# Pairs 0 to 2 reordered: x of pair 1 in three loads, identities of W on VectorE, T2 and T3 and the last chunk in halves

## The chip, the core and the metric

The kernel runs on one core of one Trainium2 chip. The metric is the time of one execution on the device in microseconds (us); of several runs the median counts. The work is spread over TensorE (PE, matmuls), VectorE (DVE), ScalarE (ACT), GpSimd (POOL) and SyncE (SP), which issues most transfers (DMAs). ACT issues some of them.

## The reference

```python
def _L0(x, conditions, weights):                 # x (128, 128, 1024), weights (200, 128, 128)
    return jnp.einsum('bct,bcd->bdt', x, weights[conditions])
def _L1(x, W, A, Bm, scalings, adapter_idx):     # W (1024, 1024), A (8, 16, 1024), Bm (8, 1024, 16)
    H = jnp.einsum('btd,od->bto', x, W)
    xa = jnp.einsum('btd,brd->btr', x, A[adapter_idx])
    delta = jnp.einsum('btr,bor->bto', xa, Bm[adapter_idx]) * scalings[adapter_idx][:, None, None]
    return H + delta
x = x + _L0(x, cond, cond_weights)
x = x + _L1(x, W, A, Bm, scalings, adapter)
```

Everything is float32. For each of the 128 batches, a 128 x 1024 matrix, this is (I + Wc^T) X (I + W^T + low rank): Wc is picked for the batch out of 200, the low-rank part out of 8 adapters.

## The kernel before

The two residuals are folded in as identities. `add_eye` adds one to the diagonal of W^T, `wc_eye` to that of Wc. The right factor is applied first, and Wc last, in the `final` matmuls.

Two batches make a pair, so there are 64 pairs (NP). The x of a pair is seen as 2 x 2 blocks of 128 x 512: row 1 is the first batch (a11, a12), row 2 the second (a21, a22). W^T + I is 2 x 2 blocks of 512 x 512 (B11, B12, B21, B22, in `arena`). A Strassen-Winograd scheme makes a pair out of seven block products. It needs four sums of x blocks (`left_sum`, `left_sums`: s1 to s4) and four sums of B blocks (`right_sum`: T1, T2, T3, N4), which are made once, in place: T2 overwrites T1, and N4 overwrites T2, so each waits until the one before is cast.

A float32 matmul is three passes in float32r: hi by hi, hi by lo, lo by hi. ACT casts the high part (`x_high`, `w_high`), DVE subtracts it to leave the low part (`x_low`, `w_low`). A product is 4 k-steps of 3 passes, 12 matmuls 128 x 512 (L370). The four result blocks of a pair are Z11, Z22, Z12, Z21. Each goes through `z_sum` (DVE, not for Z21), `z_high` (ACT), `z_low` (DVE), `final` (3 matmuls, L405 to L407), `out_copy` (DVE or ACT) and a store (SP).

The low-rank part: `xa_product` makes x A on PE, `xa_high` and `xa_low` split it into `xa_t`, and `low_rank` adds `xa_t` times `b_sel` to the sums. `b_sel` is picked from `b_scratch`, in DRAM, into which six transfers write the scaled B parts at the start. `b_sel[0]` is loaded by SP (`load_b`), and for pair 0 `b_sel[1]` by ACT (`load_b1`), in four transfers of 128 KB each.

Pair 0 (`first_pair`) is computed without the scheme, while W still lands. Then come `pair_1`, `even_pair(2, first=True)` and `odd_pair(3)`, and a loop over two pairs a turn. From pair 2 on, every even pair does one of its seven products by the scheme on a smaller scale (`small_product`, `y_low`, `small_sum`). Its results are gathered by `add_p1_p6` and `add_p6`, which count `p2_added`, and by `keep_p5` and `keep_p4`. From pair 3 on POOL makes the `left_sums`, one pair ahead, and from pair 2 on `wc_low`. Before that DVE does both itself.

Nothing schedules this: the order on each engine is the one in its block (`@block.sync`, `tensor`, `scalar`, `vector`, `gpsimd`), and engines wait for one another by counting semaphores. An engine's block is a strict queue: what waits holds up all that is behind it.

## Time and profile before

| | |
|---|---|
| median of 3 runs | 1528.87 us (1528.53 to 1529.13) |
| profiled execution | 1529.39 us, its span 1527.6 us |
| PE busy | 1518.5 us, 99% of the span |
| DVE / ACT / POOL busy | 942.3 (62%) / 682.7 (45%) / 548.0 us (36%) |
| granted PE clock | 0.9 or more of full speed in all 40 slices |
| DMA | 233.05 MB, 153 GB/s on average |

The busy shares are averages over 1527.6 us, nearly all of it the loop. Row by row the profile gives the start of each instruction, its length, and in brackets how long its engine had been idle and what released it. A matmul's end is modelled: it is listed with 0.39 us, but the next one follows 0.23 us behind it.

### The profile page before, as it was taken

The page shows a single profiled execution, that of the slowest core. Times are in us where ns is not written, and L with a number is a line of the kernel's source. Part 1 is how long each engine was busy: PE and PEld are TensorE (multiplying, and loading weights), DVE is VectorE, ACT ScalarE, POOL GpSimd, SP SyncE. Part 2 cuts the span into 40 slices and gives each one's busy share as a digit, 9 for nine tenths or more (in the row PEclk, how much of TensorE's full clock was granted, in tenths as well). Part 3 has the DMA queues.
Part 4 walks back from the last instruction along what each step waited for, and adds up shares of the span by engine and source line. Part 5 has one row for each costly group of instructions (what it writes and reads, how often), then busy time and mean ns, then how long its engine had stood idle before and what let it go on. Part 6 is the DMA issues. An engine that isn't in the chain of part 4 may idle for free.

```text
span 1527.6 us, 31852 instructions
## 1 busy us (share of the span) xinstructions
PE 1518.5 (99%) x9049; PEld 1274.7 (83%) x9049; DVE 942.3 (62%) x1472; ACT 682.7 (45%) x1393; POOL 548.0 (36%) x568
## 2 busy tenths in 40 slices
PE   9999999999999999999999999999999999999998
...
GB/s 296 142 184 149 127 155 171 144 162 111 171 157 141 178 123 149 151 161 165 138 133 149 177 144 157 115 165 164 141 173 117 160 151 148 171 131 140 151 155 86
DMA packets 119382, 233.05 MB, mean 153 GB/s; under 512 B 17859, under 2 KB 50629, under 8 KB 119365
## 3 DMA queue, kind: packets, MB, share of 16 engines
...
q10 hardware_dynamic: 768, 1.57, 0.3%
...
q14 instruction: 11, 0.08, 0.0%
...
## 4 chain that ended last, share of the span: by engine, by line
PE 95%; DVE 2%; DMA 1%; issue 0%; SPq 0%; ACT 0%; DVEq 0%; ACTq 0%
PE a_ps L370 44%; PE b_ps L370 22%; PE d_ps L381 6%; PE c_ps L381 4%; PE xa_ps L390 4%; PE out_ps L405 4%; PE out_ps L407 4%; PE out_ps L406 4%; PE a_ps L397 2%; PE b_ps L397 1%; PE c_ps L397 1%; DMA arena<-w_t_dram 1%; DMA b_scratch<-x_lo 0%; DMA b_sel<-b_scratch 0%; DVE x_lo L978 0%
## 5 line engine op out<-in xcount | busy, mean ns | idle before, releaser
L370 PE MATMUL a_ps<-w_parts,x_hi 128*128 128x512 f32 x2016 | 621.3, 389 | 0.0
L370 PEld LDWEIGHTS a_ps<-w_parts,x_hi 128*128 128x128 f32 x2016 | 378.4, 188 | 77.0 <-issue 0.4
L370 PE MATMUL a_ps<-w_parts,x_lo 128*128 128x512 f32 x1008 | 392.3, 389 | 0.0
L370 PE MATMUL b_ps<-w_parts,x_hi 128*128 128x512 f32 x1008 | 311.2, 390 | 0.0
L978 DVE TENSOR_TENSOR x_lo<-x_sum,x_hi 128x512 fp32r<-128x512 f32 x252 | 173.7, 689 | 155.3 <-ACT x_hi L691 155.3
L370 PEld LDWEIGHTS a_ps<-w_parts,x_lo 128*128 128x128 f32 x1008 | 189.2, 188 | 39.9
L370 PEld LDWEIGHTS b_ps<-w_parts,x_hi 128*128 128x128 f32 x1008 | 187.1, 188 | 37.4 <-issue 0.2
L978 DVE TENSOR_TENSOR x_lo<-x_raw,x_hi 128x512 fp32r<-128x512 f32 x127 | 89.1, 702 | 173.7 <-ACT x_hi L691 173.7
L370 PE MATMUL b_ps<-w_parts,x_lo 128*128 128x512 f32 x504 | 196.1, 389 | 0.0
L691 ACT CAST x_hi<-x_sum 128x512 fp32r<-128x512 f32 x252 | 156.4, 621 | 76.0 <-PE a_ps L370 58.5
L1300 POOL TENSOR_TENSOR wc_raw<-wc_raw,ident 128x128 f32<-128x128 f32 x124 | 56.1, 473 | 338.6 <-DMA wc_raw<-cond_w_dram 338.6
L691 ACT CAST x_hi<-x_raw 128x512 fp32r<-128x512 f32 x127 | 79.9, 629 | 173.6 <-PE a_ps L370 173.6
L1271 POOL TENSOR_TENSOR x_sum<-x_raw 128x512 f32<-128x512 f32 x61 | 79.0, 1295 | 199.2 <-DVE x_lo L978 199.2
L1274 POOL TENSOR_TENSOR x_sum<-x_raw,x_sum 128x512 f32<-128x512 f32 x61 | 78.6, 1289 | 190.2 <-DVE x_lo L978 190.2
L1267 POOL TENSOR_TENSOR x_sum<-x_raw 128x512 f32<-128x512 f32 x61 | 80.0, 1311 | 173.9 <-DVE x_lo L978 172.0
L740 ACT CAST z_parts<-m 128x512 fp32r<-128x512 f32 x128 | 79.6, 622 | 98.9 <-DVE m L1043 98.9
L1101 DVE COPY out_b<-out_ps 128x512 f32<-128x512 f32 x126 | 86.1, 683 | 49.2 <-PE out_ps L407 49.2
L370 PEld LDWEIGHTS b_ps<-w_parts,x_lo 128*128 128x128 f32 x504 | 94.6, 188 | 19.9
L1050 DVE TENSOR_TENSOR z_parts<-m,z_parts 128x512 fp32r<-128x512 f32 x128 | 88.2, 690 | 35.8 <-ACT z_parts L740 35.5
L760 ACT COPY m<-b_ps 128x512 f32<-128x512 f32 x63 | 37.1, 589 | 162.2 <-PE b_ps L370 162.2
L1269 POOL TENSOR_TENSOR x_sum<-x_sum,x_raw 128x512 f32<-128x512 f32 x61 | 103.5, 1697 | 4.8
L405 PE MATMUL out_ps<-z_parts,wc_hi 128*128 128x512 f32 x256 | 100.2, 391 | 1.7 <-DVE z_parts L1050 1.7
...
## 6 DMA issues: line engine op xcount, KB each, us to landing
...
out_dram<-out_a SPq DMA_DIRECT2D x128, 256.0 KB, 2.4
out_dram<-out_b SPq DMA_DIRECT2D x128, 256.0 KB, 4.4
a_sel<-a_t_dram SPq DMA_DIRECT2D x128, 128.0 KB, 4.7
wc_raw<-cond_w_dram SPq DMA_DIRECT2D x128, 64.0 KB, 4.4
...
```

The source lines that it names most:

```text
L370: mm = nc.tensor.matmul(bank[:, :], lhs[home[s]][:, t], w_parts[s][:, v, k, :], start=OPENS[s] and k == 0 and v == 0 and lhs is x_hi, stop ...
L381: mm = nc.tensor.matmul(bank[:, half * QUARTER:(half + 1) * QUARTER], lhs[:, t], right[:, v, k, :], start=opens and k == 0 and v == 0 and ...
L405: nc.tensor.matmul(o, wc_hi[:, j, :], zh, start=True, stop=False)
L691: nc.scalar.copy(x_hi[home[s]][:, :], left(s, slot)).then_inc(y_hi_ready if s == 3 else x_hi_ready, 1)
L740: nc.scalar.copy(z_parts[c % 2][:, 0, :], src[:, :]).then_inc(z_hi_ready, 1)
L978: nc.vector.tensor_tensor(x_lo[home][:, :], left(s, slot), x_hi[home][:, :].bitcast(F32), ALU.subtract).then_inc(y_lo_ready if s == 3 else ...
L1050: nc.vector.tensor_tensor(z_parts[c % 2][:, 1, :], src[:, :], z_parts[c % 2][:, 0, :].bitcast(F32), ALU.subtract).then_inc(z_lo_ready, 1)
L1101: nc.vector.tensor_copy(out_sb[c], out_ps[c % 2][:, :]).then_inc(out_cross_ready, 1)
L1267: nc.gpsimd.tensor_tensor(s1, a21, a22, ALU.add).then_inc(sum_ready, 1)
L1269: nc.gpsimd.tensor_tensor(s2, s1, a11, ALU.subtract).then_inc(sum_ready, 1)
L1271: nc.gpsimd.tensor_tensor(s3, a11, a21, ALU.subtract).then_inc(sum_ready, 1)
L1274: nc.gpsimd.tensor_tensor(s4, a12, s2, ALU.subtract).then_inc(sum_ready, 1)
```

## The change

It touches pairs 0 to 2 and the last chunk of the last pair. The loop is as before.

- x of pair 1 comes in three loads: the first half of its first batch (256 KB), ahead of SP's wait for `b_scratch`; then the four loads of `b_sel[0]`; then the whole second batch (512 KB) and the second half of the first (256 KB).
- ACT casts that first quarter (`x_high(0, 1)`) ahead of `load_b1`.
- The eight 128 x 128 additions of the identity to B11 and B22 move from POOL to DVE.
- T2, its cast and low part, T3's cast and the cast of N4's parts are made in halves of 128 x 1024.
- DVE's and ACT's order in pairs 0 to 2 is changed in several places, and POOL's `left_sums` of pair 3 wait for `p2_added` 3.
- Of the last chunk, Z21 of the last pair, `z_low`, the finals, the copy and the store are done in two halves of 256 columns. DVE copies the first and SP stores it, ACT copies and stores the second.

```diff
...
+            def load_x1(h):
+                sp.dma_start(x_raw0[:, 0:1, h * HALF:(h + 1) * HALF].rearrange("p b (k c) -> p b k c", k=KH),
+                             x_t[2:3, :, h * KH:(h + 1) * KH, :].rearrange("b p k c -> p b k c")
+                             ).then_inc(x1_loaded[h], 16)
...
-            load_x(1, 0)
+            load_x1(0)
             sp.wait_ge(b_saved, 96)
             load_b(adapters, 0)
+            sp.dma_start(x_raw0[:, 1:2, :], x_t[3:4, :, :, :].rearrange("b p k c -> p b (k c)")
+                         ).then_inc(x_loaded[0], 16)
+            load_x1(1)
...
-            sp.wait_ge(out_cross_ready, 2 * NP)
-            store(B - 1, Z21)
+            sp.wait_ge(last_ready[0], 1)
+            sp.dma_start(out[B - 1:B, :, 0:QUARTER].rearrange("b c t -> (b c) t"), out_sb[Z21][:, 0:QUARTER]
+                         ).then_inc(stored[Z21], 16)
...
             final(NP - 1, Z12)
             pe.wait_ge(out_diag_ready, 2 * NP)
-            final(NP - 1, Z21)
+            for h, bank in enumerate((out_ps[1], d_ps)):
+                pe.wait_ge(z_lo_ready, 4 * NP + h)
+                cols = slice(h * QUARTER, (h + 1) * QUARTER)
+                zh, zl = z_parts[1][:, 0, cols], z_parts[1][:, 1, cols]
+                nc.tensor.matmul(bank[:, 0:QUARTER], wc_hi[:, 1, :], zh, start=True, stop=False)
+                nc.tensor.matmul(bank[:, 0:QUARTER], wc_hi[:, 1, :], zl, start=False, stop=False)
+                nc.tensor.matmul(bank[:, 0:QUARTER], wc_lo[:, 1, :], zh, start=False, stop=True
+                                 ).then_inc(final_done, 1)
...
                 w_high(1, slice(1024 * h, 1024 * (h + 1)))
+            x_high(0, 1, 0, 1, second=True)
             act.wait_ge(idx_loaded, 32)
             load_b1()
             wc_high(0, first=True)
-            x_high(0, 1, 0, 1, second=True)
-            x_high(1, 1, 0, 1, second=True)
-            act.wait_ge(t_ready, 3)
-            w_high(2)
-            act.wait_ge(b_saved, 96)
-            x_high(2, 1, 0, 1, second=True)
+            for h in range(2):
+                act.wait_ge(t_ready, 3 + h)
+                w_high(2, slice(1024 * h, 1024 * (h + 1)))
             z_high(0, Z11, None, first=True)
             z_high(0, Z22, None, first=True)
+            x_high(1, 1, 0, 1, second=True)
+            x_high(2, 1, 0, 1, second=True)
...
                 take_m1(p, bank)
-                x_high(4, p, 1, i)
-                xa_high(p, 0)
+                if first:
+                    xa_high(p, 0)
+                    x_high(4, p, 1, i)
+                else:
+                    x_high(4, p, 1, i)
+                    xa_high(p, 0)
...
-            z_high(NP - 1, Z21, a_ps[1])
+            act.wait_ge(prod_done, 6 * NP - 6)
+            act.wait_ge(final_done, 4 * NP - 2)
+            nc.scalar.copy(z_parts[1][:, 0, :], a_ps[1][:, :]).then_inc(z_hi_ready, 1)
             out_copy(NP - 1, Z22)
+            out_copy(NP - 1, Z12)
+            act.wait_ge(final_done, 4 * NP + 1)
+            act.wait_ge(stored[Z21], 16 * (NP - 1))
+            nc.scalar.copy(out_sb[Z21][:, QUARTER:HALF], d_ps[:, 0:QUARTER]).then_inc(last_ready[1], 1)
+            act.wait_ge(last_ready[1], 1)
+            act.dma_start(out[B - 1:B, :, QUARTER:HALF].rearrange("b c t -> (b c) t"),
+                          out_sb[Z21][:, QUARTER:HALF]).then_inc(stored[Z21], 16)
...
+            def add_eye(quarter, k, landed):
+                eye = quarter[:, k * HALF + k * P:k * HALF + (k + 1) * P]
+                dve.wait_ge(landed, 16)
+                nc.vector.tensor_tensor(eye, eye, ident[:, :], ALU.add).then_inc(eye_added, 1)
...
-            for c in range(3):
-                b_low(c)
+            b_low(0)
+            b_low(1)
+            for k in range(2):
+                add_eye(B22, k, b22_loaded[0])
+            b_low(2)
+            for k in range(2, KH):
+                add_eye(B22, k, b22_loaded[1])
             w_low(5, 7, slice(0, 1024))
             w_low(5, 8, slice(1024, 2048))
             xa_low(0, 0)
+            halves = (slice(0, 1024), slice(1024, 2048))
             dve.wait_ge(b12_loaded, 16)
-            for h in range(2):
-                cols = slice(1024 * h, 1024 * (h + 1))
+            for cols in halves:
                 right_sum(T1[:, cols], B12[:, cols], B11[:, cols])
-            for h in range(2):
-                w_low(1, 9 + h, slice(1024 * h, 1024 * (h + 1)))
-            dve.wait_ge(t_ready, 2)
-            dve.wait_ge(w_lo_ready, 10)
-            right_sum(T2, B22, T1)
+            for h, cols in enumerate(halves):
+                w_low(1, 9 + h, cols)
             wc_eye(0)
-            left_sum(1, 1, 0)
+            for h, cols in enumerate(halves):
+                dve.wait_ge(t_ready, 1 + h)
+                dve.wait_ge(w_lo_ready, 9 + h)
+                right_sum(T2[:, cols], B22[:, cols], T1[:, cols])
+            wc_low(0)
             x_low(0, 1, 0, second=True)
...
-            left_sum(2, 1, 0)
-            wc_low(0)
-            x_low(1, 1, 0, second=True)
+            for h, cols in enumerate(halves):
+                w_low(2, 11 + h, cols)
             z_sum(0, Z11, None, first=True)
             z_sum(0, Z22, d_ps, first=True)
+            left_sum(1, 1, 0)
             z_sum(0, Z12, None, first=True)
-            left_sum(4, 1, 0)
+            left_sum(2, 1, 0)
             z_low(0, Z11, None)
             z_low(0, Z22, None)
+            x_low(1, 1, 0, second=True)
+            right_sum(T3[:, 0:1024], B22[:, 0:1024], B12[:, 0:1024])
+            z_low(0, Z12, None)
+            x_low(2, 1, 0, second=True)
+            right_sum(T3[:, 1024:2048], B22[:, 1024:2048], B12[:, 1024:2048])
+            x_low(3, 1, 0, second=True)
+            z_low(0, Z21, a_ps[0])
+            w_low(4, 13, halves[0])
+            left_sum(4, 1, 0)
+            w_low(4, 14, halves[1])
             left_sum(5, 1, 0)
-            w_low(2, 11)
-            z_low(0, Z12, None)
-            z_low(0, Z21, a_ps[0])
-            x_low(2, 1, 0, second=True)
-            right_sum(T3, B22, B12)
-            x_low(3, 1, 0, second=True)
+            xa_low(1, 1)
+            x_low(4, 1, 0, second=True)
             wc_eye(1)
-            xa_low(1, 1)
-            w_low(4, 12)
-            x_low(4, 1, 0, second=True)
-            dve.wait_ge(t_ready, 3)
-            dve.wait_ge(w_lo_ready, 11)
-            right_sum(N4[:, 0:1024], B21[:, 0:1024], T2[:, 0:1024])
+            for h, cols in enumerate(halves):
+                dve.wait_ge(t_ready, 3 + h)
+                dve.wait_ge(w_lo_ready, 11 + h)
+                right_sum(N4[:, cols], B21[:, cols], T2[:, cols])
             x_low(5, 1, 0, second=True)
-            right_sum(N4[:, 1024:2048], B21[:, 1024:2048], T2[:, 1024:2048])
             z_sum(1, Z11, a_ps[1])
-            w_low(6, 13, slice(0, 1024))
+            w_low(6, 15, halves[0])
             x_low(6, 1, 0, second=True)
+            wc_low(1)
             z_sum(1, Z22, a_ps[1])
-            wc_low(1)
-            w_low(6, 14, slice(1024, 2048))
+            z_low(1, Z11, a_ps[1])
+            w_low(6, 16, halves[1])
+            z_low(1, Z22, a_ps[1])
             left_sum(1, 2, 1)
-            z_low(1, Z11, a_ps[1])
             left_sum(2, 2, 1)
...
                 if first:
+                    xa_low(p, 0)
                     left_sum(4, p, 1)
                     left_sum(5, p, 1)
                 x_low(6, p, 1)
                 out_copy(p - 1, Z12)
                 x_low(4, p, 1)
-                xa_low(p, 0)
+                if not first:
+                    xa_low(p, 0)
                 y_low(S4_, i)
                 y_low(S3_, i)
                 y_low(A22_, i)
-                if first:
-                    out_copy(p - 1, Z21)
-                    x_low(5, p, 1)
-                    add_p1_p6(i)
-                    add_p6(i)
-                else:
-                    add_p1_p6(i)
-                    add_p6(i)
-                    out_copy(p - 1, Z21)
-                    x_low(5, p, 1)
+                add_p1_p6(i)
+                add_p6(i)
+                out_copy(p - 1, Z21)
+                x_low(5, p, 1)
...
-            z_low(NP - 1, Z21, a_ps[1])
-            out_copy(NP - 1, Z12)
-            out_copy(NP - 1, Z21)
+            dve.wait_ge(z_hi_ready, 4 * NP)
+            for h in range(2):
+                cols = slice(h * QUARTER, (h + 1) * QUARTER)
+                nc.vector.tensor_tensor(z_parts[1][:, 1, cols], a_ps[1][:, cols], z_parts[1][:, 0, cols].bitcast(F32),
+                                        ALU.subtract).then_inc(z_lo_ready, 1)
+            dve.wait_ge(final_done, 4 * NP)
+            dve.wait_ge(stored[Z21], 16 * (NP - 1))
+            nc.vector.tensor_copy(out_sb[Z21][:, 0:QUARTER], out_ps[1][:, 0:QUARTER]).then_inc(last_ready[0], 1)
...
                 y_sums(i, first)
+                if first:
+                    pool.wait_ge(p2_added, 3)
                 left_sums(p + 1, 0, i)
...
```

On ACT, at the end of pair 0 (`w_parts1` is T1's cast, `b_sel1` the low-rank factor of pair 0's second batch, `x_raw0` x of pair 1, `x_sum` its left sums), the order before:

```order
L668 CAST w_parts1<-arena 128x1024 [waits t_ready] x2
L787 TENSOR_LOAD adapter_sb [waits idx_loaded]
L787 ISA x2
L790 ISA [waits b_saved]
L790 DMA b_sel1<-b_scratch 32x1024 x4
L779 CAST wc_hi<-wc_raw 128x256 [waits wc_eye_added]
L691 CAST x_hi0<-x_raw0 128x512 [waits x_loaded0]
L691 CAST x_hi1<-x_sum0 128x512 [waits sum_ready]
```

and after:

```order
L692 CAST w_parts1<-arena 128x1024 [waits t_ready] x2
L717 CAST x_hi0<-x_raw0 128x512 [waits x1_loaded0]
L813 TENSOR_LOAD adapter_sb [waits idx_loaded]
L813 ISA x2
L816 ISA [waits b_saved]
L816 DMA b_sel1<-b_scratch 32x1024 x4
L805 CAST wc_hi<-wc_raw 128x256 [waits wc_eye_added]
L692 CAST w_parts2<-arena 128x1024 [waits t_ready] x2
```

The cast of pair 1's first block now stands ahead of the four loads of `b_sel1`, and T2's cast, in halves, ahead of the casts of the left sums.

On DVE, in pair 2 (`x_raw1` is its x, `x_sum2` and `x_sum3` are s3 and s4, `xa_t` the low-rank left factor, `x_lo4` and `x_lo5` hold parts of the small products), the order before:

```order
L984 TENSOR_TENSOR x_lo4<-y_sum,x_hi4 128x256 [waits y_hi_ready] x2
L1077 TENSOR_TENSOR x_sum2<-x_raw1 128x512 [waits x_lo_ready]
L1077 TENSOR_TENSOR x_sum3<-x_raw1,x_sum1 128x512 [waits x_lo_ready,sum_ready]
L978 TENSOR_TENSOR x_lo6<-x_raw1,x_hi6 128x512 [waits x_hi_ready]
L1101 COPY out_b<-out_ps0 128x512 [waits stored2,final_done]
L978 TENSOR_TENSOR x_lo0<-x_sum2,x_hi0 128x512 [waits x_hi_ready]
L1056 TENSOR_TENSOR xa_t0<-xa_ps,xa_t0 64x128 [waits xa_hi_ready]
L1056 TENSOR_TENSOR xa_t1<-xa_ps,xa_t1 64x128 [waits xa_hi_ready]
L984 TENSOR_TENSOR x_lo5<-y_sum,x_hi5 128x256 [waits y_hi_ready] x2
L984 TENSOR_TENSOR y_a22<-x_raw0,y_a22 128x256 [waits y_hi_ready]
L1101 COPY out_b<-out_ps1 128x512 [waits stored3,final_done]
L978 TENSOR_TENSOR x_lo1<-x_sum3,x_hi1 128x512 [waits x_hi_ready]
```

and after:

```order
L1025 TENSOR_TENSOR x_lo4<-y_sum,x_hi4 128x256 [waits y_hi_ready] x2
L1097 TENSOR_TENSOR xa_t0<-xa_ps,xa_t0 64x128 [waits xa_hi_ready]
L1097 TENSOR_TENSOR xa_t1<-xa_ps,xa_t1 64x128 [waits xa_hi_ready]
L1125 TENSOR_TENSOR x_sum2<-x_raw1 128x512 [waits x_lo_ready]
L1125 TENSOR_TENSOR x_sum3<-x_raw1,x_sum1 128x512 [waits x_lo_ready,sum_ready]
L1019 TENSOR_TENSOR x_lo6<-x_raw1,x_hi6 128x512 [waits x_hi_ready]
L1149 COPY out_b<-out_ps0 128x512 [waits stored2,final_done]
L1019 TENSOR_TENSOR x_lo0<-x_sum2,x_hi0 128x512 [waits x_hi_ready]
L1025 TENSOR_TENSOR x_lo5<-y_sum,x_hi5 128x256 [waits y_hi_ready] x2
L1025 TENSOR_TENSOR y_a22<-x_raw0,y_a22 128x256 [waits y_hi_ready]
L1037 TENSOR_TENSOR m1<-d_ps,m1 128x512 [waits m1_ready,small_done]
L1039 TENSOR_TENSOR m1<-d_ps,m1 128x256 [waits p2_added]
```

`xa_low` moved ahead of the two left sums, and the additions into `m1` ahead of the copy of `out_ps1`.

## Rows read from the trace of the kernel before

**Rows 1.** The chain that ended last: start us, us, what.
```profile
17.37 7.06 DMA b_scratch<-x_lo
...
25.96 5.97 DMA b_sel<-b_scratch
...
33.46 2.74 PE a_ps L370 x12
```
**Rows 2.** Busy us (instructions) by stretch; last PE clock, DMA share, GB/s.
```profile
33.00:57.00 24.00, 23.52 (x129) 18.24 (x127) 23.04 (x30) 13.91 (x23) 0.00 (x0) 1.00 0.44 137
57.00:82.00 25.00, 23.32 (x174) 19.46 (x175) 24.74 (x37) 13.84 (x29) 12.68 (x11) 1.00 0.57 167
82.00:113.00 31.00, 31.00 (x145) 25.44 (x148) 18.78 (x29) 14.83 (x30) 12.69 (x15) 1.00 0.63 193
```
**Rows 3.** Timeline of PE: start, us, instruction [idle before <-releaser].
```profile
30.50 0.39 PE L412 MATMUL b_ps<-w_parts,x_hi 128*128 128x512 f32 x1
32.06 0.47 PE L397 MATMUL c_ps<-b_sel,xa_t 128*128 128x512 f32 x1 [1.17 <-DMA b_sel<-b_scratch]
...
57.40 0.47 PE L405 MATMUL out_ps<-z_parts,wc_hi 128*128 128x512 f32 x1 [0.88 <-DVE z_parts L1050]
...
60.41 0.70 PE L370 MATMUL a_ps<-w_parts,x_hi 128*128 128x512 f32 x2
...
75.83 0.47 PE L397 MATMUL a_ps<-b_sel,xa_t 128*128 128x512 f32 x1 [0.64 <-DVE xa_t L1056]
...
80.57 0.47 PE L381 MATMUL d_ps<-t_parts,x_hi 128*128 128x256 f32 x2 [0.61 <-DVE p_b L1004]
```
**Rows 4.** Timelines of SP and ACT (SPq, ACTq: issuing), end of pair 0.
```profile
18.47 0.74 SPq L227 DMA_DIRECT2D x_raw<-x_t_dram  x1
...
24.75 1.78 ACTq L790 DMA_DIRECT2D b_sel<-b_scratch  x4
28.98 0.41 ACT L779 CAST wc_hi<-wc_raw 128x256 fp32r<-128x256 f32 x1 [4.10 <-DVE wc_raw L1090]
```
**Rows 5.** By tile: x of pair 1; ACT's four b_sel; b_sel from 32.8.
```profile
DMA to landing us min/median/max: 9.2/9.2/9.2
...
DMA to landing us min/median/max: 3.7/4.7/6.2
...
DMA to landing us min/median/max: 2.3/2.8/3.0
```
**Rows 6.** Timeline of DVE in pairs 0 to 2.
```profile
28.46 0.49 DVE L1090 TENSOR_TENSOR wc_raw<-wc_raw,ident 128x128 f32<-128x128 f32 x2
...
35.30 1.29 DVE L1050 TENSOR_TENSOR z_parts<-m,z_parts 128x512 fp32r<-128x512 f32 x2
...
48.57 1.22 DVE L957 TENSOR_TENSOR arena<-arena 128x1024 f32<-128x1024 f32 x1
...
59.58 0.69 DVE L978 TENSOR_TENSOR x_lo<-x_raw,x_hi 128x512 fp32r<-128x512 f32 x1
...
70.92 0.68 DVE L1077 TENSOR_TENSOR x_sum<-x_raw 128x512 f32<-128x512 f32 x1
...
80.01 0.41 DVE L1004 TENSOR_TENSOR p_b<-d_ps,p_b 128x256 f32<-128x256 f32 x1
```
**Rows 7.** Timeline of ACT in pair 2.
```profile
72.22 0.25 ACT L772 CAST xa_t<-xa_ps 64x128 fp32r<-64x128 f32 x1
...
75.14 0.59 ACT L764 COPY u<-a_ps 128x512 f32<-128x512 f32 x1
```
**Rows 8.** Timeline of the last chunk.
```profile
1522.55 0.69 DVE L1050 TENSOR_TENSOR z_parts<-a_ps,z_parts 128x512 fp32r<-128x512 f32 x1 [2.08 <-ACT z_parts L740]
...
1523.38 0.47 PE L405 MATMUL out_ps<-z_parts,wc_hi 128*128 128x512 f32 x1 [0.82 <-DVE z_parts L1050]
...
1524.36 0.69 DVE L1101 COPY out_b<-out_ps 128x512 f32<-128x512 f32 x1 [0.52 <-PE out_ps L407]
```
**Rows 9.** By tile: the three stores from 1520 on.
```profile
DMA to landing us min/median/max: 2.0/2.0/2.0
```

More of the change, by code:

```diff
@@ L163, in bass_cond_then_lora @@
         x_loaded = [sem(f"x_loaded{s}") for s in range(2)]
+        x1_loaded = [sem(f"x1_loaded{h}") for h in range(2)]
         wc_loaded = sem("wc_loaded")
@@ L219, in bass_cond_then_lora @@
         out_cross_ready = sem("out_cross_ready")
+        last_ready = [sem(f"last_ready{h}") for h in range(2)]
         block = ctx.enter_context(nc.Block())
@@ L686, in x_high @@
                                             6: 6 * p - 6}[s])
-                if s in (0, 3, 6):
+                if second and s in (0, 3):
+                    act.wait_ge(x1_loaded[s // 3], 16)
+                elif s in (0, 3, 6):
                     act.wait_ge(x_loaded[slot], 16 * nth)
@@ L861, in _ @@
             take_u2(1, a_ps[1])
-            act.wait_ge(t_ready, 5)
-            w_high(6, slice(0, 1024))
-            act.wait_ge(t_ready, 6)
-            w_high(6, slice(1024, 2048))
+            for h in range(2):
+                act.wait_ge(t_ready, 7 + h)
+                w_high(6, slice(1024 * h, 1024 * (h + 1)))
             x_high(6, 1, 0, 1, second=True)
+            z_high(1, Z11, a_ps[1])
             out_copy(0, Z12, first=True)
             out_copy(0, Z21, first=True)
-            z_high(1, Z11, a_ps[1])
             z_high(1, Z22, a_ps[1])
@@ L1070, in left_sum @@
                         dve.wait_ge(b_lo_ready, 3)
-                elif s in (2, 5):
+                if p == 1 and s != 1:
+                    dve.wait_ge(x1_loaded[s // 5], 16)
+                if s in (2, 5):
                     dve.wait_ge(sum_ready, 4 * p - (3 if s == 2 else 2))
@@ L1101, in out_copy @@
                 nc.vector.tensor_copy(out_sb[c], out_ps[c % 2][:, :]).then_inc(out_cross_ready, 1)
+            dve.wait_ge(ident_ready, 1)
+            add_eye(B11, 0, b11_loaded[0])
             x0_low(0)
-            for k in range(KH):
-                w_low(0, k + 1, slice(512 * k, 512 * (k + 1)))
-                if k == 1:
-                    x0_low(1)
+            add_eye(B11, 1, b11_loaded[1])
+            w_low(0, 1, slice(0, 512))
+            add_eye(B11, 2, b11_loaded[2])
+            w_low(0, 2, slice(512, 1024))
+            x0_low(1)
+            add_eye(B11, 3, b11_loaded[3])
+            w_low(0, 3, slice(1024, 1536))
+            w_low(0, 4, slice(1536, 2048))
             x0_low(2)
@@ L1165, in _ @@
             left_sum(1, 2, 1)
-            z_low(1, Z11, a_ps[1])
             left_sum(2, 2, 1)
-            z_low(1, Z22, a_ps[1])
             z_sum(1, Z12, a_ps[1])
@@ L1248, in _ @@
             odd_pair(NP - 1, NP // 2 - 1, last=True)
-            z_low(NP - 1, Z21, a_ps[1])
-            out_copy(NP - 1, Z12)
-            out_copy(NP - 1, Z21)
+            dve.wait_ge(z_hi_ready, 4 * NP)
+            for h in range(2):
+                cols = slice(h * QUARTER, (h + 1) * QUARTER)
[4 more added lines that the diff above has]
+            nc.vector.tensor_copy(out_sb[Z21][:, 0:QUARTER], out_ps[1][:, 0:QUARTER]).then_inc(last_ready[0], 1)
         @block.gpsimd
         def _(pool):
-            def add_eye(quarter, k):
-                eye = quarter[:, k * HALF + k * P:k * HALF + (k + 1) * P]
-                nc.gpsimd.tensor_tensor(eye, eye, ident[:, :], ALU.add).then_inc(eye_added, 1)
             def left_sums(p, slot, nth):
@@ L1312, in _ @@
             pool.wait_ge(ident_ready, 1)
-            for k in range(KH):
-                pool.wait_ge(b11_loaded[k], 16)
-                add_eye(B11, k)
-            for k in range(KH):
-                if k % 2 == 0:
-                    pool.wait_ge(b22_loaded[k // 2], 16)
-                add_eye(B22, k)
             wc_eye(2)
```

21 lines of the change are left out of this document (12 added, 9 removed).

## Prediction

> **What bounds the kernel now.** I read the chain of waits first, then the busy time by stretch, then PE's rows wherever PE had been idle, and for each gap the engine that ended it. The chain is matmuls almost from end to end: twelve take 2.74 us [rows 1], 0.23 us apart, and a listed length of 0.39 [rows 3] runs 0.16 past that pitch. So PE loses the bracketed idle plus 0.16 at each gap. From 82 us PE is busy for 31.00 of 31.00 us [rows 2]. Only the gaps before that and the end after PE's last matmul can be won.
>
> The gaps [rows 3]: 1.33 us at 32.06, where PE waits for `b_sel[0]`; 1.04 at 57.40 and 0.20 at 60.41, for low parts from DVE; 0.80 at 75.83; 0.77 at 80.57. They are 4.1 us together, and smaller ones that are not shown add some 1.5. At 75.83 the row names `xa_t`, but that was made well before; `take_u2` on ACT ended at 75.14 + 0.59 = 75.73 [rows 7], so that is the releaser. Behind the b_sel gap stands a slow load: 5.97 us from its last issue [rows 1], and ACT's four took 3.7 to 6.2 against 2.3 to 3.0 later with idle queues [rows 5]. x of pair 1, 1 MB issued at 18.47, is on the same SP queue ahead of them and took 9.2 us [rows 4, 5]. The DVE gaps come from a full DVE: 23.04 of 24.00 us in 33 to 57, 24.74 of 25.00 in 57 to 82, then only 18.78 of 31.00 [rows 2]. DVE is the bound up to 82 and has slack from there, so what DVE wins is kept until the last of these gaps and then passes to PE.
>
> **The change part by part.**
>
> *x in three loads.* The b_scratch write landed at 17.37 + 7.06 = 24.43 [rows 1], x at 18.47 + 9.16 = 27.63 [rows 4, 5]. So 1 MB took some 3.2 us after the write, a quarter 0.8: the first quarter lands at about 25.2. ACT casts it at once and then issues `b_sel[1]`, four at 0.46 us [rows 4], from about 26.0 to 27.9; before they began at 24.75, so this is a delay of 1.3 us. `b_sel[0]` on SP no longer has 768 KB ahead of it and lands at 28 to 29 in place of 31.93. `b_sel[1]`: the last issue at 27.4, plus between 2.3 and 6.2 [rows 5]. I take 3.8, between the middle and the quiet end, since 768 KB of x run beside it but the other b_sel is nearly in: it lands at 31.2, with 29.7 and 33.6 as ends. PE is free at 30.73 [rows 3]; two low-rank matmuls run, the third waits until 31.2. PE starts pair 1 at about 31.9, where it did at 33.3, five low-rank matmuls after 32.06. That is 1.4 us ahead, but it only counts if DVE keeps up.
>
> *Identities on DVE, T2 in halves.* The trace has no such add on DVE in W. The nearest row is `wc_eye`, two of 128x128 in 0.49 [rows 6], so eight cost at most 2.0 us. Before, DVE waited for POOL's adds through ACT's casts, 1.43 us ahead of the cast of B22. I take the two as even, between 0.5 lost and 1 gained. Then T1, T1's low parts and T2 are over at about 27.7. `wc_high(0)` on ACT stands behind the b_sel issues now: 27.9 to 28.3 where it ran at 28.98 [rows 4]. DVE goes on with `wc_low(0)` at 28.35, and before it stood at `wc_eye(0)`, over at 28.86 [rows 6].
>
> *DVE from there to pair 2.* The list to `x_low(0, 2)`, which starts pair 2 on PE, holds 27 operations of 128x512, two in 1.29 or 0.60 us apart [rows 6], 10 halves of 128x1024 at 1.14 (listed 1.22 with its end) and 1.7 us of small ones: 16.2 + 11.4 + 1.7 = 29.3 us. Before, the same list took from 28.86 to 59.58 + 0.69 = 60.27 [rows 6], 31.4 us, so DVE idled for 2.1 us in it, waiting for casts of whole 128x2048 tiles and late x. Halves let it start on the first while ACT casts the second; I leave 0.4 us of waiting (bounds 0 and 1.2). 28.35 + 29.3 + 0.4 and 0.1 of tail give 58.1, 2.17 us ahead. PE starts pair 2 at 58.24 where it did at 60.41 [rows 3]. PE's own work could be there about 0.5 sooner: 1.4 come from pair 1's start and 1.1 from the gap at 57.40, since DVE now makes `z_low(1, Z11)` some 2 us before PE asks. So DVE decides here.
>
> *Pair 2, first gap.* `take_u2` ended 75.73, which is 4.13 after `left_sum(4, 2)` ended at 71.60 [rows 6, 7]: DVE's left sum, ACT's cast, product 4's chain and ACT's queue. DVE's 2.17 lose 0.61 here, because `xa_low` now comes ahead of the left sum: 70.05. On ACT the two xa casts, 0.28 us apart [rows 7], are out of the way: 70.05 + 4.13 - 0.56 = 73.62, and PE goes on at 73.72 instead of 75.83, 2.11 ahead. PE arrives at 72.86 and still waits 0.86 here.
>
> *Pair 2, second gap.* At 80.57 PE waits for `add_p6`, over at 80.01 + 0.41 [rows 6]. It moves ahead of a copy and a low part (1.2 us) and is at about 74.9; PE asks at 77.6. This gap, 0.77 + 0.08, goes whole: 2.11 + 0.85 = 2.96 us. POOL pays: its left sums of pair 3 start at 74.9 instead of 72.34, and by the pitch of POOL's rows `x_low(2, 3)` ends at 78.8 and Z22's sum at 81.3 against 82.2 when PE needs it, slack 1 us.
>
> *The last chunk.* Before: `z_low` from 1522.55, PE from 1523.38, copy from 1524.36 to 1525.05 [rows 8], the store 2.0 after its issue [rows 9]. In halves the second `z_low` ends within 0.1 of the whole, but PE's last three matmuls are half as wide (0.12 us apart), 0.38 saved. The copy takes 0.41, the half-width row [rows 6], instead of 0.69: 0.3 saved. ACT issues that store behind its own copy, some 0.1 lost. I take 0.55, between 0.3 and 0.85, and nothing for the smaller store. The Trainium skill ("SBUF — State Buffer", section "The DMA setup-cost knee") has a transfer cost some 2 us whatever its size, plus its bytes at 436 GB/s; an estimate by that page is 0.3 us less for 128 KB than for 256. The row of 256 KB in 2.0 us agrees with the fixed part and leaves nothing for the bytes; by the page the sum would be 0.3 larger.
>
> *The sum.* 2.95 + 0.55 = 3.5 us. Against the profiled execution, 1529.39, it is 1525.9; against the median 1528.87, 0.5 lower, 1525.4. I state the median. Run to run this kernel is told from no change at about 0.2%, 3.06 us: faster is below 1525.81.
>
> **The rivals.**
>
> *b_sel[1] late and POOL tight.* ACT's loads share the DMA engines with 768 KB on SP. If they take as long as in this trace's slower half, 4.7 us, `b_sel[1]` lands at 32.1, pair 1 starts 0.9 us later, and so do the DVE sums that need the low-rank results: a gain of 2.6, so 1526.3. For it: both queues were busy when 4.7 was measured. Against it: x and the other b_sel were in those queues then, and now only x. The Trainium skill ("DMA: Bandwidth & Descriptors", section "Queues, rings and completion order") has each engine serve its queues in turn, a packet at a time, which would take half the rate from `b_sel[1]` until x is in. The spread of 3.7 to 6.2 against 2.3 to 3.0 [rows 5] agrees. The same 1526.3 follows if the POOL sums slip by 1 us past their slack. Chance 0.3.
>
> *Every gap closes.* If the 0.86 left at `take_u2` and 1.1 of the smaller waits go as well, the gain is 2.96 + 0.55 + 2.0, 1523.3. It needs DVE to be done with the left sum 1 us sooner than worked out. Chance 0.1.
>
> *DVE re-spends it.* The eight adds (2.0 us) could stay on DVE's path in full, and the new order put a cast wait of 0.45 us in pair 1. Then DVE reaches pair 2 only 0.3 ahead, and with the second gap's 0.85 and the end's 0.55 the gain is 1.7: 1527.2. The change then doesn't do what its order is for. Against it: DVE stands idle ahead of those adds. Chance 0.06.
>
> *Slower.* The quarter of x lands no sooner than x did, 27.63, because it is served with the write ahead of it and the rest of SP's queue; ACT holds `load_b1` until then, issues the last at 29.8, and it takes 6.2: `b_sel[1]` at 36.0. The third low-rank matmul waits for it, and DVE's sums of pair 0 wait for that, so each us past 31.2 costs a us: 4.8 lost of 3.5, 1530.2. It turns slower than before once `b_sel[1]` lands after 34.7. Chance 0.04.
>
> **How the numbers follow.** The forecast has 0.5, its own range 1524.6 to 1526.2. The cases, in order of time: 1523.3 (0.1), 1525.4 (0.5), 1526.3 (0.3), 1527.2 (0.06), 1530.2 (0.04). The forecast's own spread crosses 1525.81, and I count 0.4 of its 0.5 as faster; of the second, spread by 0.7 to either side, 0.06. Faster 0.56, slower 0.04, the same 0.40. The range, 1523.7 to 1527.5, leaves out the slow case, most of the one in which every gap closes, and the tails of the others, under 2 in 10 together.
>
> **What would show it.** Right: the low-rank row of PE at 30.7, at most 0.5 us of gap before the third; pair 2's first product at 58.2; the gap at `take_u2` still there, near 0.9; none before the S3 product; DVE no longer full in 57 to 80; the last store issued by ACT, near 1521.5. Wrong: `b_sel[1]` landing past 32.1, a new PE gap in 82 to 90 behind POOL's left sums, DVE waiting over 1.2 us in pair 1, or the last copy no sooner than before.

## The result: 0.15% slower, and the time spread over 4 us

The changed kernel takes 1531.14 us in the median of 20 executions (1529.10 to 1533.55), the kernel before 1529.14 (1528.28 to 1529.62). The ratio is 1.0015, with a 95% interval of 1.0008 to 1.0021. Forecast were 1525.4 and a range of 1523.7 to 1527.5. The time lies 3.6 us above its upper end, and the change loses 2.0 us where 3.5 were to be won.

The spread is a result too. The kernel before varies by 1.3 us, this one by 4.4, and its executions fall into groups by their mean granted PE clock: at 1.0 four of them, 1529.10 to 1530.21; at 0.999 thirteen, 1530.82 to 1532.40; at 0.998 three, 1533.44 to 1533.55. The profiled execution, 1533.55, is the slowest, so it shows the loss at its largest.

PE's waits in the changed kernel: in us in total, times, the longest.

```profile
PE d_ps L411 <- DMA b_sel<-b_scratch: 4.1, 1, 4.1
PE xa_ps L435 <- POOL ident L1373: 1.5, 1, 1.5
PE a_ps L411 <- issue: 0.8, 1, 0.8
PE a_ps L384 <- DVE x_lo L1019: 0.6, 1, 0.6
PE out_ps L683 <- ACT out_a L777: 0.6, 1, 0.6
PE a_ps L411 <- DVE m L1084: 0.5, 1, 0.5
```

The first line answers to the gap at 32.06 in [rows 3]. It was 1.17 us there, behind `b_sel[0]`; it is 4.1 here, behind `b_sel[1]`, the half that ACT loads. The gaps at 57.40 and 80.57 are gone. The last line is new, the sum of Z22 on DVE, and the gap at the start of pair 2 grew, to 0.64 + 0.16 us at 65.31 from 0.20 at 60.41.

PE's timeline, the same places as in [rows 3]:

```profile
30.88 0.39 PE L411 MATMUL b_ps<-b_sel,xa_t 128*128 128x512 f32 x1
35.34 0.80 PE L411 MATMUL d_ps<-b_sel,xa_t 128*128 128x512 f32 x1 [4.07 <-DMA b_sel<-b_scratch]
35.93 1.05 PE L411 MATMUL a_ps<-b_sel,xa_t 128*128 128x512 f32 x2
36.78 1.05 PE L384 MATMUL a_ps<-w_parts,x_hi 128*128 128x512 f32 x2
...
65.31 0.70 PE L384 MATMUL a_ps<-w_parts,x_hi 128*128 128x512 f32 x2 [0.64 <-DVE x_lo L1019]
...
80.92 0.47 PE L411 MATMUL a_ps<-b_sel,xa_t 128*128 128x512 f32 x1 [0.84 <-issue]
...
90.01 0.50 PE L411 MATMUL a_ps<-b_sel,xa_t 128*128 128x512 f32 x1 [0.50 <-DVE m L1084]
```

The two matmuls at 36.78 are listed with 1.05 us, where two took 0.62 or 0.70 before. The granted clock says why. Busy time by stretch, of the changed kernel, with the clock as the third number from the right; the last three lines answer to [rows 2]:

```profile
32.00:34.00 2.00, 0.00 (x0) 0.00 (x0) 1.02 (x2) 0.62 (x1) 0.00 (x0) 0.87 1.06 236
34.00:35.30 1.30, 0.00 (x0) 0.00 (x0) 0.00 (x0) 0.00 (x0) 0.00 (x0) 0.50 1.16 307
37.00:39.00 2.00, 2.00 (x6) 1.52 (x6) 1.98 (x4) 1.22 (x2) 0.00 (x0) 0.50 0.49 145
39.00:41.00 2.00, 2.00 (x8) 1.53 (x6) 2.00 (x4) 0.62 (x1) 0.00 (x0) 0.67 0.52 158
...
33.00:57.00 24.00, 21.32 (x108) 16.66 (x109) 18.04 (x28) 13.29 (x23) 0.00 (x0) 0.86 0.43 132
57.00:82.00 25.00, 23.53 (x169) 19.36 (x168) 24.56 (x39) 14.78 (x32) 5.85 (x6) 1.00 0.54 156
82.00:113.00 31.00, 30.50 (x143) 25.29 (x142) 20.81 (x30) 12.46 (x25) 15.01 (x14) 1.00 0.61 193
```

While PE stands for `b_sel[1]`, the clock falls to 0.50, the lower of its two levels (1.2 in place of 2.4 GHz), and it stays there for some 5 us after PE has work again. The fifteen matmuls from 35.34 to 41.27 take 5.9 us; at 0.23 us apart they would take 3.4, so 2.5 us go here. The Trainium skill ("TensorE: Matmul & The Clock Gate", section "Part 1: The HAM clock gate") says that an idle array goes to half rate and wins the full rate back only by work; the rows agree, at 0.50. In the kernel before PE's longest wait, once it had begun, was the 1.17 us at 32.06, and its clock was 1.00 in every stretch of [rows 2].

The landing of `b_sel`, by tile, in the changed kernel: ACT's four and SP's four, from issue, min, median, max.

```profile
L816 ACTq DMA_DIRECT2D b_sel<-b_scratch x4: 366/383/384, 26.7 to 28.2; - x4
DMA to landing us min/median/max: 3.5/6.0/7.1
...
DMA to landing us min/median/max: 2.4/2.5/3.3
```

SP's four now land 2.4 to 3.3 us behind their issue (before, the last took 5.97 [rows 1]). ACT's are issued 2.0 us later than before and take up to 7.1 (before, 6.2 [rows 5]). The last lands at 35.29.

### The profile page after: what moved, and what is told of

The parts are those of the page before. It is cut to its first block, busy times and chain, and to the rows that moved or that the text cites. A ratio compares the mean times of both kernels' runs of the same rounds, so it can differ in the third digit from the quotient of the medians.

```text
span 1531.7 us, 31876 instructions
## 1 busy us (share of the span) xinstructions
PE 1520.2 (99%) x9052; PEld 1277.2 (83%) x9052; DVE 944.2 (62%) x1484; ACT 684.4 (45%) x1397; POOL 544.7 (36%) x560
## 4 chain that ended last, share of the span: by engine, by line
PE 94%; DVE 2%; DMA 2%; issue 1%; SPq 0%; ACT 0%; POOL 0%; ACTq 0%; DVEq 0%
PE a_ps L384 44%; PE b_ps L384 22%; PE d_ps L395 6%; PE c_ps L395 4%; PE xa_ps L404 4%; PE out_ps L419 4%; PE out_ps L421 4%; PE out_ps L420 4%; PE a_ps L411 2%; PE b_ps L411 1%; PE c_ps L411 1%; DMA scal<-scalings_dram 1%; DVE x_lo L1019 1%; DMA b_sel<-b_scratch 0%; DMA x_raw<-x_t_dram 0%
## 5 line engine op out<-in xcount | busy, mean ns | idle before, releaser
L1025 DVE TENSOR_TENSOR x_lo<-y_sum,x_hi 128x256 fp32r<-128x256 f32 x124 | 99.4, 840 | 0.9
```

The lines of the kernel that those rows point to most:

```text
L1025: nc.vector.tensor_tensor(lo, y_raw(n), hi.bitcast(F32), ALU.subtract).then_inc(y_lo_ready, 1)
```

## The experiments

Fourteen runs follow, in four groups, each group beside the kernel before on one chip; one of them is the changed kernel again. Times are compared with that neighbour: 1528.95 for the first group, 1528.89 for the second and third, 1529.03 for the last. Against its neighbours the changed kernel is at +2.0 and +2.3.

The 95% interval of a run's ratio to its neighbour is about 1.4 us to either side. By it alone the changed kernel and pe_busy are slower, u2_z_ahead and best_t3 faster, and the other runs can't be told from the kernel before or lie at the edge. Smaller differences of medians are given below as they were measured; where the argument rests on them, rows of the profiles stand beside them, and where none do, the text says so.

**b1_first**: what undoing one order on ACT gives back.

```diff
-            x_high(0, 1, 0, 1, second=True)
             act.wait_ge(idx_loaded, 32)
             load_b1()
+            x_high(0, 1, 0, 1, second=True)
             wc_high(0, first=True)
```

> The changed kernel, with ACT issuing the four loads of b_sel[1] ahead of its cast of the first quarter of x, as before the change. Theory A, the loss is one late load and the half clock behind it: the issues move from 26.8 to 28.2 back to about 25.4 to 26.8, so that x's 768 KB stand behind them and not between them; b_sel[1] lands by 32 instead of 35.3, PE's gap shrinks from 4.1 to about 1 us, the granted clock stays full in 33 to 57, and the time is about 1526. Theory B, DVE is the bound and the late load only covers it: pair 1 starts sooner, the same us come back as waits on DVE further on, and the time stays at 1530 or more.

1528.31 us, -0.64 beside its neighbour: 2.6 better than the changed kernel, from moving one line. PE's wait and, in 33 to 57, its clock:

```profile
PE c_ps L411 <- DMA b_sel<-b_scratch: 0.8, 1, 0.8
...
33.00:57.00 24.00, 23.63 (x130) 18.75 (x130) 23.55 (x35) 15.31 (x26) 0.00 (x0) 1.00 0.55 162
```

The landing and the clock did as theory A has it: the last `b_sel[1]` lands at 31.82, the wait is 0.8 us and the clock 1.00. The wait is now for `b_sel[0]`, whose last load lands at 31.48, and not for `b_sel[1]`. The time did not do so: 1526 was expected, so a second loss remains, of some 2.3 us. It is taken up below.

**x_after_b1**: SP waits for `b_sel[1]` ahead of x's 768 KB.

```diff
+            sp.wait_ge(b_sel_loaded[1], 64)
             sp.dma_start(x_raw0[:, 1:2, :], x_t[3:4, :, :, :].rearrange("b p k c -> p b (k c)")
...
```

> The changed kernel, with SP holding back the other 768 KB of pair 1's x until b_sel[1] has landed. Nothing else on ACT: the issues stay at 26.8 to 28.2. Theory A, with sharing as the cause: the four land 2.3 to 2.8 us behind their issue, the last near 30.8, PE has no gap there and the clock stays full; the second batch of x lands near 34 and DVE's first left sum waits about 1 us for it, so 1526 to 1527. If the late issue was the cause and not the sharing, the last lands past 33 all the same and the time stays above 1529. Theory B: the gap goes and the time stays at 1530 or more.

1530.26 us, +1.3. On the disputed point, late issue or sharing, it is clear. ACT's four loads, by tile:

```profile
L817 ACTq DMA_DIRECT2D b_sel<-b_scratch x4: 375/384/773, 26.2 to 27.6; - x4
DMA to landing us min/median/max: 3.4/3.4/3.5
```

3.4 us each instead of 3.5 to 7.1, the last at 30.98: what SP issues beside them is what slows them. The wait holds back two things, x (768 KB) and, since SP's queue is strict, the two loads of `load_a` (128 KB each) behind it. It is x that counts first: in after_again, below, where `load_a` is issued at 29.87, the second of ACT's four would have been due at 30.0 by the 3.4 us, and it took 5.3. What `load_a` adds to the last two is not told apart. The price of the wait is `load_a` itself. PE's timeline there:

```profile
37.31 1.08 PE L405 MATMUL xa_ps<-x_raw,a_sel 128*32 128x128 f32 x26 [2.54 <-DMA a_sel<-a_t_dram]
```

So the wait moved from `b_sel` to `a_sel`, and with it the half clock: 0.75 on average from 35 to 41. It came later here: the clock is 1.00 until 38.0, 0.7 us after PE goes on, and then 0.50 for 3.4 us.

**pe_busy** and **pe_busy9**: PE is given 16 or 9 matmuls of the identity to do before it waits.

```diff
+                for _ in range(16):      # 9 in pe_busy9
+                    nc.tensor.matmul(xa_ps[:, 0:P], ident[:, :], ident[:, :], start=True, stop=True)
                 pe.wait_ge(b_sel_loaded[1], 64)
```

> The changed kernel, with 16 matmuls of the identity by itself put on PE ahead of its wait for b_sel[1]; they write a part of xa_ps that is not in use then, and nothing reads them. b_sel[1] lands as late as in the changed kernel, near 35.3. If the half clock behind the wait is a part of the loss: the 15 matmuls from 35.3 on take 3.5 us instead of 5.9, and the time falls by about 2 us, to 1529.2. If only the wait counts, since DVE has as much to do behind it: 1531 as in the changed kernel.

> The changed kernel with 9 matmuls of the identity ahead of PE's wait for b_sel[1], over at 33.2 us; nothing reads what they write. b_sel[1] lands between 33.8 and 35.3, so PE stands for 1 to 2 us instead of 3 to 4. If the half clock is a part of the loss, the clock stays full and the time is that of PE's start alone: some 1530.1, about 1 us below the changed kernel, and its executions lie close together. If the wait alone counts: as the changed kernel, 1531.1.

**after_again**: the changed kernel unchanged, beside pe_busy9.

> The changed kernel itself once more, beside pe_busy9 on one chip: 1531.1 by the first measurement, and a second trace of when b_sel[1] lands and of the clock behind it. By the 20 executions first measured, those with a mean granted clock of 1.0 should lie near 1529.6 and those with 0.998 above 1533.

pe_busy took 1530.72 (+1.8), with a full clock; but the 16 matmuls ran until 34.68 while `b_sel[1]` had landed at 33.79, so its time alone can't tell the two apart. Its rows still serve, at full clock: its third low-rank matmul starts at 34.68, 2.53 us behind b1_first's, and its pair 3 at 100.95, 2.52 behind. pe_busy9 took 1529.83 (+0.8; 1529.37 to 1530.10), the changed kernel beside it 1531.32 (+2.3; 1529.72 to 1533.11). The half clock is therefore worth about 1.5 us of the median. Clock in pe_busy9:

```profile
35.00:41.00 6.00, 6.00 (x54) 4.50 (x53) 5.76 (x10) 4.79 (x10) 0.00 (x0) 1.00 0.53 141
```

Two profiled executions show it more sharply, since they differ by 0.3 us in when PE goes on (starts on PE, us):

| PE row | before | b1_first | pe_busy9 | after_again | changed | best_t3 |
|---|---|---|---|---|---|---|
| third low-rank matmul of pair 0 | 32.60 | 32.15 | 33.51 | 33.80 | 35.34 | 32.24 |
| low-rank matmul behind `take_u2`, pair 2 | 75.83 | 75.33 | 76.80 | 79.74 | 80.92 | 73.23 |
| first low-rank matmul of pair 3 | 98.88 | 98.43 | 99.86 | 102.80 | 103.97 | 96.85 |

From pe_busy9 to after_again, 0.29 us become 2.94; from b1_first to pe_busy9, both at full clock, 1.36 become 1.43. So at full clock, here and in pe_busy, PE's late start costs what it is late. Granted clock of after_again, as it waits and after:

```profile
31.00:33.00 2.00, 0.00 (x0) 0.00 (x0) 1.44 (x2) 0.50 (x1) 0.00 (x0) 1.00 1.04 261
33.00:33.80 0.80, 0.00 (x1) 0.00 (x1) 0.00 (x0) 0.12 (x1) 0.00 (x0) 0.50 1.08 287
37.00:39.00 2.00, 2.00 (x6) 1.60 (x5) 2.00 (x4) 1.05 (x2) 0.00 (x0) 0.50 0.76 223
```

**tail_only**: the kernel before with only the last chunk in halves, as in the diff above.

> The kernel before, with only the last chunk in halves. From the sum of the prediction: 0.55 us less (0.3 to 0.85), 1528.6. Rival: the smaller store and the longer way over ACT give it back, 1529.1.

1528.64 us, -0.31, at the lower end of the bounds and too little to be told from nothing by the medians alone. In the profiles the way from ACT's cast to the last landing is 4.70 us instead of 5.14. The halved store that ACT issues, by tile, lands no sooner behind its issue:

```profile
DMA to landing us min/median/max: 2.1/2.1/2.1
```

256 KB took 2.0 [rows 9]. So the fixed part of a transfer is there, some 2 us as the Trainium skill has it ("SBUF — State Buffer", section "The DMA setup-cost knee"), and the 0.3 us less for half the bytes, the prediction's estimate by that page, is not.

**x_held** and **x_first**: on b1_first, x's other 768 KB later (behind `load_a` and a wait for `b_sel[1]`), or earlier (all three loads ahead of `b_sel[0]`).

```diff
-            sp.dma_start(x_raw0[:, 1:2, :], ...)       # behind load_b(adapters, 0)
-            load_x1(1)
...
             load_a(adapters, 1)
+            sp.wait_ge(b_sel_loaded[1], 64)            # x_held
+            sp.dma_start(x_raw0[:, 1:2, :], ...)
+            load_x1(1)
...
             load_x1(0)
+            sp.dma_start(x_raw0[:, 1:2, :], ...)       # x_first
+            load_x1(1)
             sp.wait_ge(b_saved, 96)
```

> The kernel b1_first, with the other 768 KB of x issued behind the a_sel loads and only once b_sel[1] has landed. If x beside them is what makes the b_sel loads land 5 to 6 us behind their issue: the last lands at 30 instead of 31.8, PE's wait of 1 us for them goes, and DVE starts on pair 0's sums 1 us sooner; x lands by 33.5, just in time for the first left sum: 1527.4. If the eight b_sel loads make each other slow, they land at 31.5 all the same: 1528.3.

> The kernel b1_first, with all three loads of x issued ahead of b_sel, at the place of the one load of before. What the three loads with b_sel between them are worth: if they bring b_sel[0] forward to any use, this one is slower by the 0.5 us by which pair 1 starts sooner in b1_first, 1528.8. If DVE decides when pair 2 starts, it is the same: 1528.3.

x_held took 1529.48 (+0.6). The last `b_sel[1]` lands at 31.49 though nothing of x runs beside it: issued together, the eight loads hold up each other, as its second theory has it (only `load_a`'s two run beside the last of them), and x comes too late on top. x_first took 1528.56 (-0.3). So the three loads of x are worth about 0.3 us, once ACT issues first; these are medians alone, and too close to be told from nothing.

**pool_free, u2_z_ahead, best**: on b1_first, the waits that remain in pair 2. pool_free takes out POOL's wait. u2_z_ahead keeps it and has the other two edits; best is pool_free with the first of those.

```diff
-                if first:
-                    pool.wait_ge(p2_added, 3)          # pool_free, best
...
                 if first:
                     xa_high(p, 0)
+                    take_u2(p, bank)
                     x_high(4, p, 1, i)
...
+                if first:
+                    z_sum(p, Z11, bank, i=i)
+                    z_sum(p, Z22, bank)
                 x_low(2, p + 1, 0)
                 x_low(0, p + 1, 0)
```

> The kernel b1_first (1528.31), with POOL's new wait for p2_added 3 taken out, so that it makes the left sums of pair 3 as soon as x lets it, as before the change. In b1_first PE waits 0.66 us late in pair 2 for the sum of Z22, which DVE makes behind two low parts that wait for POOL's sums. Theory A: that wait is POOL's late start, and it goes: 1527.7. Rival: without it POOL and DVE work at the same time earlier, DVE's operations there take 1.2 us instead of 0.7 as they did in the kernel before, and PE waits that much longer before the small products: 1528.3 or more.

> The kernel b1_first, in pair 2 alone with take_u2 put ahead of ACT's cast of s3 (it only needs product 2), and with the sums of Z11 and Z22 ahead of DVE's two low parts of pair 3. If the two waits left in pair 2, 1.0 us for take_u2 and 0.66 for Z22's sum, are the order on ACT and DVE and nothing more: both go, 1526.7. If PE is held by DVE's speed up to there, the first one comes back as a wait for x_low(4) right behind: 1527.6.

> The kernel b1_first with POOL's wait taken out (pool_free, 1527.39) and take_u2 ahead of ACT's cast of s3 in pair 2, which took 1.0 us of waiting away in u2_z_ahead. If the two gains are at different places and add: 1526.4. If the second is only a wait for DVE by another name, PE waits for x_low(4) instead: 1527.2.

pool_free took 1527.39 (-1.5) and u2_z_ahead 1527.27 (-1.6): each takes some 0.9 us away. Together they don't add: best took 1527.47 (-1.4). DVE's timeline shows why. The same two low parts, for the small products, in u2_z_ahead and then in best, there with POOL's rows:

```profile
73.73 0.75 DVE L1025 TENSOR_TENSOR x_lo<-y_sum,x_hi 128x256 fp32r<-128x256 f32 x2
```

```profile
74.78 2.94 DVE L1025 TENSOR_TENSOR x_lo<-y_sum,x_hi 128x256 fp32r<-128x256 f32 x2
...
79.04 0.41 DVE L1045 TENSOR_TENSOR p_b<-d_ps,p_b 128x256 f32<-128x256 f32 x1
...
72.68 1.63 POOL L1330 TENSOR_TENSOR x_sum<-x_raw 128x512 f32<-128x512 f32 x1 [2.71 <-issue]
...
75.98 1.47 POOL L1334 TENSOR_TENSOR x_sum<-x_raw 128x512 f32<-128x512 f32 x1
```

In best POOL makes its left sums from 72.68 to 77.45, beside them, and they take four times as long. The sum that PE waits for comes at 79.45, and the gap of 80.57 in [rows 3] is back, 0.9 us. In the changed kernel POOL waits until 82.27 and it is DVE's next low parts that suffer:

```profile
79.71 0.75 DVE L1025 TENSOR_TENSOR x_lo<-y_sum,x_hi 128x256 fp32r<-128x256 f32 x2
...
85.99 1.06 DVE L1019 TENSOR_TENSOR x_lo<-x_sum,x_hi 128x512 fp32r<-128x512 f32 x1 [1.89 <-ACT x_hi L717]
86.98 1.78 DVE L1019 TENSOR_TENSOR x_lo<-x_raw,x_hi 128x512 fp32r<-128x512 f32 x1
88.68 0.68 DVE L1084 TENSOR_TENSOR m<-c_ps,m 128x512 f32<-128x512 f32 x1
89.28 0.67 DVE L1084 TENSOR_TENSOR m<-a_ps,m 128x512 f32<-128x512 f32 x1
...
82.27 1.29 POOL L1330 TENSOR_TENSOR x_sum<-x_raw 128x512 f32<-128x512 f32 x1 [6.99 <-DVE p_b L1045]
```

The last of DVE's lines is the sum of Z22 for which PE waits at 90.01. POOL's wait only chooses which DVE operations pay. The Trainium skill ("SBUF — State Buffer", section "Who interferes with whom") has a DVE instruction with two SBUF inputs contend with a POOL instruction that reads SBUF; these are such, and 2.94 against 0.75 us agrees, while sums out of PSUM keep their 0.68.

**best_t3**: best, with T3's halves moved on DVE, the first to where DVE stood for the low-rank results.

```diff
+            right_sum(T3[:, 0:1024], B22[:, 0:1024], B12[:, 0:1024])
             z_sum(0, Z11, None, first=True)
...
-            right_sum(T3[:, 0:1024], B22[:, 0:1024], B12[:, 0:1024])
+            right_sum(T3[:, 1024:2048], B22[:, 1024:2048], B12[:, 1024:2048])
             z_low(0, Z12, None)
             x_low(2, 1, 0, second=True)
-            right_sum(T3[:, 1024:2048], B22[:, 1024:2048], B12[:, 1024:2048])
```

> The kernel best, with the first half of T3 on DVE ahead of the sum of Z11 of pair 0 and the second half ahead of its z_low for Z12. DVE waits 0.7 us there for the low-rank results, and this sum needs nothing late. If DVE's standstills in pairs 0 and 1 are what is left of the loss up to pair 2: PE starts pair 2 0.7 us sooner and the time falls by 0.5 to 0.7, 1525.8. If PE is held elsewhere by then: as best, 1526.4.

1526.37 us, -2.5 (1526.16 to 1526.81), the ratio 0.9984 with an interval of 0.9975 to 0.9993. It beats both kernels, and the 1.1 us between it and best, in one group on one chip, is more than the 0.7 expected. DVE's timeline at that place, in b1_first and then in best_t3:

```profile
29.03 2.35 DVE L992 TENSOR_TENSOR w_parts<-arena,w_parts 128x1024 fp32r<-128x1024 f32 x2
32.12 0.69 DVE L1084 TENSOR_TENSOR m<-c_ps,m 128x512 f32<-128x512 f32 x1 [0.73 <-PE c_ps L411]
33.03 0.69 DVE L1084 TENSOR_TENSOR m<-d_ps,m 128x512 f32<-128x512 f32 x1 [0.23 <-PE a_ps L411]
```

```profile
31.53 1.22 DVE L998 TENSOR_TENSOR arena<-arena 128x1024 f32<-128x1024 f32 x1
32.78 0.69 DVE L1084 TENSOR_TENSOR m<-c_ps,m 128x512 f32<-128x512 f32 x1
33.39 0.68 DVE L1084 TENSOR_TENSOR m<-d_ps,m 128x512 f32<-128x512 f32 x1
```

**pair2_before** and **eyes_pool**: what the parts are worth. pair2_before is tail_only with pair 2's order of best, and everything ahead of pair 2 as before the change. eyes_pool is best with the eight identities on POOL again.

```diff
-            dve.wait_ge(landed, 16)                    # eyes_pool: add_eye leaves DVE's block
-            nc.vector.tensor_tensor(eye, eye, ident[:, :], ALU.add).then_inc(eye_added, 1)
+            nc.gpsimd.tensor_tensor(eye, eye, ident[:, :], ALU.add).then_inc(eye_added, 1)
```

> The kernel before, with the last chunk in halves and pair 2's new order on DVE and ACT, take_u2 ahead too and no wait of POOL; pairs 0 and 1 and all loads as before. What the change to pairs 0 and 1 and to the loads is worth: from the waits of the trace of before, 0.88 at take_u2, 0.85 at the small product and 0.3 at the end go, 1526.9, and the rest of best's gain, some 0.5, is the change to pairs 0 and 1. If the new order of pairs 0 and 1 is worth the 2.2 us at pair 2's start that the prediction gave it: best is 2 us faster than this one.

> The kernel best, with the eight identities of W on POOL again as before the change. The prediction took the move to DVE as even, between 0.5 lost and 1 gained: 1526.4, or up to 1527.4 if POOL holds DVE for the 1.4 us that it did in the trace of before.

pair2_before took 1528.05 (-0.8), 1.2 us above what was expected: the gap at `take_u2` went, the one at the small product stayed (0.88 us), for the reason shown by best. Between it and best lie 0.6 us of the medians, so the new order of pairs 0 and 1 with all its loads, with ACT issuing first, is worth about that, not 2 us. eyes_pool took 1527.35 beside best's 1527.47: the move of the identities is even.

## Why the prediction was wrong, step by step

Two steps failed, of about the same weight. The late landing of `b_sel[1]` with the half clock behind it costs 2.6 to 2.9 us, from b1_first to the changed kernel. And without them the change still wins 0.6 us (b1_first) where 3.5 were forecast, because most of what DVE and pair 2 were to win is not there. Two of the prediction's own signs of being wrong came: `b_sel[1]` past 32.1, and a new gap of PE behind POOL's left sums, at 90.01.

**The landing of `b_sel[1]`: the term that was mis-sized.** It was put at 31.2, between 29.7 and 33.6. The last issue was forecast at 27.4 and came at 27.57 in after_again and 28.15 in the changed kernel's profile, its slowest execution; but the 3.8 us behind it were 6.2 and 7.1 (5.9 in pe_busy9). Rows of 2.3 to 6.2 us were there, and I took a value near the quiet end because only 768 KB ran beside it. With those held back it takes 3.4 (x_after_b1). The first rival named this mechanism, but let it cost 0.9 us. At 33.5, with a full clock, pe_busy9 is 1.44 us behind b1_first.

**The half clock: missing altogether.** No case had it, since the trace before has no row of it. 1.5 us of the median and 2.65 in one pair of profiles are its price, and it makes most of the spread: with full clock, in pe_busy and pe_busy9, the executions lie within 0.9 us. The landing makes some of it too, since the changed kernel and after_again, both with the half clock, differ by 1.5 us in when PE goes on and by 1.2 us at pair 3. The rule "each us past 31.2 costs a us" held without it, as the table shows, and failed with it. The slow rival had the right place and sign. Its trigger was wrong: the quarter of x was hardly late (25.79 in the changed kernel; forecast 25.2), the b_sel loads were. Its turning point, 34.7, was wrong too: after_again's `b_sel[1]` lands at 33.75, and it loses. The half clock is not the only reason: pe_busy9 goes on at 33.51 with a full clock and loses 0.8 us, because there were only 0.6 us to lose (b1_first) and not 3.5.

**DVE up to pair 2: 2.17 us forecast, 0.70 measured** in b1_first, where `b_sel[1]` holds nothing up (61.17 for 61.87 at the first `final` in pair 2). DVE began its list there at 28.09 (forecast 28.35; before 28.86) and ended `x_low(0, 2)` at 59.57, so the list took 31.5 us, as long as before (31.4), and all of the 0.70 comes from the earlier start. With the forecast's 29.3 us of work DVE stood for about 2 us in it, above the upper bound of 1.2; that is the 0.4 us of waiting that was mis-sized. The profile brackets 1.2 us of it as idle: the 0.73 and 0.23 shown at best_t3, and 0.26 for a cast. The order had DVE ready for the low-rank results before PE had them: b_sel[0] landed at 31.48 there, and the forecast said 28 to 29. best_t3 wins 1.1 us by giving DVE other work at that point. So the new order took two waits for casts away (0.39 and 0.34 us in the trace of before), and it made the one for the low-rank results longer, 0.73 us where it was 0.40. The rival in which DVE re-spends its gain had this outcome nearly right, 0.3 us ahead at pair 2, but not its cause: the eight adds on DVE are even (eyes_pool).

**Pair 2: 0.79 us more forecast, a quarter of a us lost.** PE was to be 2.11 us ahead behind the first gap and 2.96 behind the second; b1_first is 0.50 ahead behind the first and 0.45 at pair 3. The wait at `take_u2` was 0.84 + 0.16 in the changed kernel, for 0.86 forecast. The gap at the small product went, as forecast. The slack of 1 us behind POOL's late sums was not there: 0.50 + 0.16 us at 90.01. The step that failed took POOL's pitch from rows but left DVE's low parts at 0.69 us, and beside POOL they take 1.06 and 1.78. Rows of 1.18 us and more lay in the trace of before at just that place, while POOL made the same sums (72.34 to 77.08):

```profile
73.33 1.18 DVE L978 TENSOR_TENSOR x_lo<-x_sum,x_hi 128x512 fp32r<-128x512 f32 x1
...
75.18 2.19 DVE L984 TENSOR_TENSOR x_lo<-y_sum,x_hi 128x256 fp32r<-128x256 f32 x2
```

**The end.** 0.55 forecast, 0.44 in the profile and 0.31 in the medians. The order of events was as forecast; the halved store lost 0.1 (2.13 us for 2.00).

**Identities.** Taken as even, and even (eyes_pool).

Added up, beside the kernel before: 0.6 us won in b1_first (0.3 of them at the end, by tail_only), 1.4 lost by the late landing at full clock (pe_busy9 against b1_first), 1.5 by the half clock (after_again against pe_busy9). That gives after_again's 2.3 by the way it is worked out, so the sum is no test of its parts; the rows in the table are. The first measurement gave 2.0.

What stays open: why the last of the same loads takes 6.2 us in one execution and 7.1 in another, and which executions of the changed kernel keep the full clock.
